# A graph network on one core: two fp16 parts for the last stage's weights and table rows, remainders for two sender tiles at once, and the finish spread over three engines

## The chip, the core and the metric

The kernel runs on one core of a Trainium2 chip. The core has five engines with queues of their own: TensorE (PE in the profile) for matrix products, VectorE (DVE), ScalarE (ACT), GpSimd (POOL), and SyncE (SP), which here issues transfers. Each engine works through its program in order; an instruction that waits for a semaphore holds up all that stand behind it on the same engine. The metric is the device time of one execution in microseconds (us), the median of several.

## What is computed

Two graph layers over 6,250 nodes of 256 features and 206,250 edges, each followed by a residual and a layer norm. The last stage is the second layer and its norm:

```python
h = x @ W                      # 256 features
s, t = h @ a[:256], h @ a[256:]
e = exp(-leaky_relu(s[src] + t[dst], 0.2))         # one weight per edge
h_prime = segment_sum(e * h[dst], src) / segment_sum(e, src)
x = layernorm(x + relu(h_prime))
```

## The kernel before

The nodes are padded to 49 tiles of 128. Earlier stages compute attention within a node, count the edges between each pair of nodes (a dense table of counts in fp16), sum the first layer's messages by matrix products with these counts, and update the rows; the update also leaves a table row of 258 columns per node (the 256 features of h, then s and t, of which the first is overwritten by 1.0, so that one product gives the sum of the weights too). A flag is set if max |s|, |t| exceeds SPAN or if the edges are irregular; then a walk over single edges is taken instead (weigh_and_sum, the Else branches). It is not taken in the profiled execution.

The last stage (weigh_and_sum, from L1608) treats receivers in seven groups J of seven tiles. For a group it goes over all 49 sender tiles t. A weight is min(s_exp, t_cap) x count, where s_exp holds exp(-0.8 s) of all receivers on all partitions, and t_cap is exp(0.8 t); the factor exp(-t), t_scale, is put on the table rows. For each tile:

- VectorE makes 128 x 896 weights (weigh, L1813), in fp32;
- ScalarE rounds them to fp32r (round_high, L1910): the high part;
- VectorE subtracts (weights_low, L1821): the low part, the remainder;
- TensorE does, for each of the seven receiver tiles r, three products of 258 columns into accumulator r: high weights x high rows, high weights x low rows, low weights x high rows (products, L1965 to L1967), 21 matmuls a tile. The last two tiles of a group (four in the last group) are done receiver by receiver, so that the accumulators end one after another.

Weights have four slots (three for a stretch of tiles 20 to 28); free_block waits until a slot has been read. SP loads the counts seven tiles ahead by transposing transfers (load_counts, L1692).

Group 0 differs: beside the above, ScalarE rounds each table row tile (round_rows, L1890) and VectorE makes its remainder (rows_low, L1789), with ROWS_AHEAD = 4: at tile t ScalarE rounds row tile t + 4 behind the weights of tile t, and VectorE makes the remainder of row tile t + 3. s_exp is made in 13 parts of four tiles: TensorE spreads the sources' values over the partitions (spread_sources, L1953) and ScalarE takes the exponential (keep_spread, L1875). The first two parts come ahead of the group; part 2 + t/2 is spread on TensorE just before tile t, for even t up to 20, and kept by ScalarE at tile t + 2, between round_high and round_rows.

The finish of group J - 1 runs inside group J. ScalarE copies the seven accumulators out behind round_high of tile 1 (keep, L1904, KEEP = 1); this waits for TensorE's end of group J - 1. VectorE inverts the sums of weights ahead of tile 4 (invert, L1805 and L1807, FINISH = 4); then, one receiver tile every four sender tiles, it multiplies, adds the residual row and takes statistics (add_and_stats, L1764 to L1772), GpSimd takes the reciprocal root (L1939), and VectorE normalises two tiles later (normalise, L1776). SP stores the rows at tile 42. The last group's finish follows it, in four parts.

## Time and profile before

| | us |
|---|---|
| median of 3 runs | 2380.71 (2378.76 to 2385.51) |
| the profiled execution: its time | 2379.58 |
| its span in the profile | 2377.8 |
| TensorE busy, over the span | 2312.7 (97%) |
| VectorE busy | 1930.1 (81%) |
| ScalarE busy | 1028.3 (43%) |
| GpSimd busy | 607.1 (26%) |
| the last stage: first weights to the end | 1488.7 to 2377.8 |

Busy times count an instruction from start to end; on an engine, neighbouring instructions overlap a little, so the step from one start to the next is the better price of an instruction in a full queue. The end of a matmul is modelled. "Idle before" is the time that the engine stood still in front of an instruction, with what ended it behind the arrow. The granted clock of TensorE is a share of 2.4 GHz; it has two levels, 1.00 and 0.50 (1.2 GHz).

### The profile page before, as it was taken

To read this page: it belongs to the slowest core of one execution; us is meant where nothing else is said; L and a number is where in the kernel's file an instruction comes from. 1 tells how busy PE (TensorE), PEld (TensorE's weight loads), DVE (VectorE), ACT (ScalarE), POOL (GpSimd) and SP (SyncE) were. 2 spreads that over 40 slices of the span, in tenths; PEclk is the share of its full clock that TensorE was granted. 3 is DMA by queue.
4 is the path that set the end of the run, shared out by engine and by line. 5 is a ranking of instruction groups with operands and counts; after the bars stand their busy time and mean duration, and the time that the engine had idled before them with its cause. 6 is when DMAs were issued, how large, how long until landed. Compare 5 with 4: busy or idle time off the path is not lost.

```text
span 2377.8 us, 47113 instructions
## 1 busy us (share of the span) xinstructions
PE 2312.7 (97%) x16121; PEld 1779.3 (75%) x16121; DVE 1930.1 (81%) x3254; ACT 1028.3 (43%) x1880; POOL 607.1 (26%) x679
## 2 busy tenths in 40 slices
PE   7999979999999999899999998999999999999997
PEld 5777645555555555566666665999999999999997
DVE  8999977777777777577777775899989898989897
ACT  2444434444444444344444544554343334333433
POOL 5999911111111111244444331000000010101010
PEclk9999989999999999999999999999999999999999
DMA  2111033333333333511241101555646455554543
GB/s 80 49 46 46 33 111 144 129 152 127 147 137 136 145 127 154 201 32 63 78 124 61 62 32 56 132 133 96 125 92 123 92 105 110 98 117 94 125 91 85
DMA packets 416739, 243.02 MB, mean 102 GB/s; under 512 B 333872, under 2 KB 408368, under 8 KB 410320
## 3 DMA queue, kind: packets, MB, share of 16 engines
q1 hardware_dynamic: 408336, 231.40, 35.4%
q10 hardware_dynamic: 7056, 6.43, 0.8%
q0 software_dynamic: 1200, 3.28, 0.5%
q8 instruction: 87, 1.43, 0.2%
q14 instruction: 60, 0.49, 0.1%
HBM read 48.25 MB, written 112.48 MB: 68 GB/s over the span
## 4 chain that ended last, share of the span: by engine, by line
PE 47%; issue 35%; POOL 2%; DMA 1%; DVE 1%; SPq 0%; POOLq 0%; ACT 0%; ACTq 0%
PE b_pagg L1556 22%; PE u_hf L681 11%; PE u_mo L665 7%; PE b_pcounts L1567 6%; POOL d_rstd L1939 2%; PE u_tp L654 2%; PE u_tp L725 0%; DMA u_agg<-agg 0%; DMA e_pair<-in_pairs,e_idx_now 0%; SPq L613 0%; DVE b_lo_hot L1142 0%; DVE b_key_hot L1142 0%; SPq L172 0%; SPq L176 0%; DMA agg<-b_sums 0%
## 5 line engine op out<-in xcount | busy, mean ns | idle before, releaser
L1965 PE MATMUL d_acc<-d_rows_high,d_weights_high 128*128 128x258 f32 x2401 | 678.7, 283 | 7.2 <-DVE d_weights_low L1821 5.3
L1966 PE MATMUL d_acc<-d_rows_low,d_weights_high 128*128 128x258 f32 x2401 | 677.6, 282 | 0.0
L1967 PE MATMUL d_acc<-d_rows_high,d_weights_low 128*128 128x258 f32 x2401 | 677.1, 282 | 0.0
L1556 PE MATMUL b_pagg<-x_parts,b_counts 128*128 128x512 f16 x2401 | 550.0, 379 | 0.0
L1910 ACT CAST d_weights_high<-d_weights 128x896 fp32r<-128x896 f32 x343 | 324.4, 947 | 479.9 <-DVE d_weights L1813 253.9
L1965 PEld LDWEIGHTS d_acc<-d_rows_high,d_weights_high 128*128 128x128 f32 x2401 | 454.1, 189 | 7.9 <-issue 6.2
L1967 PEld LDWEIGHTS d_acc<-d_rows_high,d_weights_low 128*128 128x128 f32 x2401 | 454.1, 189 | 0.0
L1966 PEld LDWEIGHTS d_acc<-d_rows_low,d_weights_high 128*128 128x128 f32 x2401 | 454.1, 189 | 0.0
L1595 ACT CAST b_counts<-b_pcounts 128x784 f16<-128x784 f32 x392 | 299.9, 816 | 269.6 <-PE b_pcounts L1567 266.6
L1821 DVE TENSOR_TENSOR d_weights_low<-d_weights,d_weights_high 128x896 fp32r<-128x896 f32 x343 | 372.4, 1086 | 44.1 <-ACT d_weights_high L1910 42.7
L1556 PEld LDWEIGHTS b_pagg<-x_parts,b_counts 128*128 128x128 f16 x2401 | 224.3, 98 | 239.0 <-issue 1.1
L1813 DVE SCALAR_TENSOR_TENSOR d_weights<-d_s_exp,d_t_cap,d_counts 128x896 f32<-128x896 f16 (+1 forms) x343 | 392.2, 1145 | 10.7 <-issue 9.1
L1142 DVE TENSOR_TENSOR b_lo_hot<-b_nodes,b_ends 128x1024 bf16<-128x1024 f16 x392 | 269.8, 688 | 105.4 <-PE b_pcounts L1567 105.1
L1939 POOL TENSOR_TENSOR d_rstd<-d_var_eps,minus_half 128x1 f32<-128x1 f32 x49 | 64.0, 1306 | 831.4 <-DVE d_var_eps L1772 831.4
L1142 DVE TENSOR_TENSOR b_key_hot<-b_keys,b_ends 128x784 bf16<-128x784 f16 x392 | 221.2, 564 | 0.0
L1567 PEld LDWEIGHTS b_pcounts<-b_key_hot,b_lo_hot 128*128 128x128 bf16 x3136 | 164.5, 99 | 58.3 <-DVE b_key_hot L1142 13.2
L1567 PE MATMUL b_pcounts<-b_key_hot,b_lo_hot 128*128 128x98 bf16 x3136 | 177.7, 209 | 11.2 <-DVE b_key_hot L1142 11.2
L410 POOL TENSOR_TENSOR av_products<-scores,v 128x2048 f32<-128x2048 f32 x49 | 183.7, 3749 | 7.4 <-POOL scores L401 2.2
L681 PE MATMUL u_hf<-u_h2T,gru 128*128 128x448 f32 x448 | 180.0, 539 | 0.0
L1467 POOL COPY b_ends<-edge_ends 128x128 f16<-128x128 f16 x98 | 36.6, 399 | 534.6 <-DMA edge_ends<-edges_found 421.5
L817 POOL TENSOR_TENSOR u_rstd<-u_var_eps,minus_half 128x1 f32<-128x1 f32 x147 | 89.5, 617 | 293.1 <-DVE u_var_eps L855 293.0
L335 PE MATMUL p_x<-av_products,ident 128*128 128x256 f32 x588 | 140.5, 390 | 9.2 <-POOL av_products L412 8.8
(174 smaller groups left out, 2666.1 us busy)
## 6 DMA issues: line engine op xcount, KB each, us to landing
edge_counts<-b_counts SPq DMA_DIRECT2D x49, 1568.0 KB, 5.2
node_table<-u_table SPq DMA_DIRECT2D x7, 903.0 KB, 4.8
qx<-in_x SPq DMA_DIRECT2D x49, 128.0 KB, 2.0
x_table<-x_tile ACTq DMA_DIRECT2D x49, 128.0 KB, 1.7
agg<-b_sums SPq DMA_DIRECT2D x49, 128.0 KB, 3.3
u_x<-x_table SPq DMA_DIRECT2D x7, 896.0 KB, 5.2
u_agg<-agg SPq DMA_DIRECT2D x7, 896.0 KB, 7.3
u_nodes<-in_x SPq DMA_DIRECT2D x7, 896.0 KB, 5.2
```

The lines of the kernel that those rows point to most:

```text
L410: nc.gpsimd.tensor_tensor(av[:, q % 2], p_b, v_b, ALU.mult).then_inc(weighted, 1)
L681: last = nc.tensor.matmul(hf[:, use % 4, 0:HALF], w[:, k, col:col + P], src[:, k, half * HALF:(half + 1) * HALF], start=(k == 0), stop=(k ...
L1142: return nc.vector.tensor_tensor(pairs, numbers.rearrange("p (c b) -> p c b", b=2).unsqueeze(1).broadcast_to(shape), paired(values, shape[ ...
L1556: last = nc.tensor.matmul(pagg[:, o, :], c16[:, o, hi, :], x1_parts[:, hi].rearrange("p m d -> p (m d)"), start=(hi == 0), stop=(hi == TIL ...
L1567: ins = nc.tensor.matmul(pcnt[:, b % 2, j, 0:KEYS], lo1[:, b % 2, j, :], key1[:, b % 2, j, :], start=True, stop=True)
L1595: nc.scalar.copy(c16[:, k, :, rows].rearrange("p t (j w) -> p t j w", w=WINDOW), counted).then_inc(kept, 1)
L1813: nc.vector.scalar_tensor_tensor(out=wgt[:, slot(t), :], in0=s_exp[:, bass.ds(J * cols, cols)], scalar=t_cap[:, t:t + 1], in1=cnt[:, t % G ...
L1821: nc.vector.tensor_tensor(wl[:, slot(t), :], wgt[:, slot(t), :], wh[:, slot(t), :], ALU.subtract).then_inc(split, 1)
L1910: nc.scalar.copy(wh[:, slot(t), :], wgt[:, slot(t), :]).then_inc(rounded, 1)
L1965: nc.tensor.matmul(acc[:, r, 0:HT], a, high[:, t, :], start=(t == 0), stop=False)
L1966: nc.tensor.matmul(acc[:, r, 0:HT], a, low[:, t, :], start=False, stop=False)
L1967: return nc.tensor.matmul(acc[:, r, 0:HT], b, high[:, t, :], start=False, stop=(t == TILES - 1))
```

## The change

Only the last stage changes, with what it needs from the stages before.

- High and low parts of weights and of table rows are fp16 instead of fp32r. To stay in fp16's range the weights get a factor of 16 and the rows one of 32, through a bias of the exponentials. SPAN falls from 40 to 4, and the flag also looks at the sums of squares of W's columns (two squares and a sum on VectorE, one matmul, and a maximum over 384 instead of 128 elements).
- Tiles are grouped in units: tile 0 alone, then (1, 2), (3, 4) and so on, 25 units, with five slots for two tiles each. VectorE makes the weights tile by tile; ScalarE rounds a whole unit in one instruction, behind the weights of its last tile; VectorE subtracts a whole unit in one instruction, behind the weights of the next unit. In group 0 the row tiles are still handled tile by tile: in VectorE's program the remainder of row tile t + 3 follows weigh(t), and the unit's subtraction follows both; in ScalarE's program keep_spread and round_rows(t + 4) for both tiles follow the unit's rounding.
- The finish inside the next group: keep behind unit 1 as round_high's, invert ahead of unit 2; then GpSimd multiplies the seven receiver tiles by the inverted sums and adds the residual rows, one instruction each of 128 x 256; VectorE takes statistics for one tile in each of units 4 to 10 and the variances of all seven in unit 11; GpSimd takes the seven reciprocal roots in one instruction and multiplies the negated means by them; ScalarE normalises with scale and bias, two tiles a unit from unit 13. The last group's finish is as before.

The core of the diff:

```diff
-SPAN = 40.0
+SPAN = 4.0
+W_NORM = 2.0
+WEIGHT_SCALE = 16.0
+ROW_SCALE = 32.0
...
+        scale = SPAN / W_NORM ** 2
+        nc.vector.scalar_tensor_tensor(out=self.squares[:], in0=self.w1[:, 0, 0:D], scalar=scale, in1=self.w1[:, 0, 0:D],
+                                       op0=ALU.mult, op1=ALU.mult).then_inc(self.squared, 1)
+        nc.vector.scalar_tensor_tensor(out=self.junk, in0=self.w1[:, 1, 0:D], scalar=scale, in1=self.w1[:, 1, 0:D],
+                                       op0=ALU.mult, op1=ALU.mult).then_inc(self.squared, 1)
+        dve.wait_ge(self.squared, 2)
+        nc.vector.tensor_tensor(self.squares[:], self.squares[:], self.junk, ALU.add).then_inc(self.squared, 1)
+        dve.wait_ge(self.squared, 3)
...
+            pe.wait_ge(weights.squared, 3)
+            nc.tensor.matmul(tp[0:1, 0, P:P + D], c["ones"][:], weights.squares[:], start=True, stop=True)
...
-            nc.vector.tensor_reduce(wide[:, 0:1], tp[0:1, 0, 0:P], AX.X, ALU.max).then_inc(st_ends, 1)
+            nc.vector.tensor_reduce(wide[:, 0:1], tp[0:1, 0, 0:P + D], AX.X, ALU.max).then_inc(st_ends, 1)
...
-    slots = 4
+    slots = 5
+    units = [(0,)] + [(t, t + 1) for t in range(1, TILES, 2)]
+    UNITS = len(units)
...
-        high, low = sb("d_rows_high", [P, TILES, HT], F32R), sb("d_rows_low", [P, TILES, HT], F32R)
+        high = sb("d_rows_high", [P, TILES, HT], F16)
+        wgt = sb("d_weights", [P, slots, 2, cols])
+        low = sb("d_rows_low", [P, TILES, HT], F16)
...
-        wgt, wh, wl = sb("d_weights", [P, slots, cols]), sb("d_weights_high", [P, slots, cols], F32R), \
-            sb("d_weights_low", [P, slots, cols], F32R)
-
-        rd, rs = sb("d_rweights", [P, GROUP]), sb("d_rstd", [P, GROUP])
-        stats, mv, ve = sb("d_stats", [P, nc.vector.BN_STATS_DIM]), sb("d_mv", [P, GROUP, 2]), sb("d_var_eps", [P, GROUP])
+        wh, wl = (sb(f"d_weights_{s}", [P, slots, 2, cols], F16) for s in ("high", "low"))
...
-        KEEP = 1
-        FINISH = 4
-        APART = 4
-        THREES = 20
+        KEEP, INVERT, STATS, NORMAL, PER_UNIT = 1, 2, 4, 13, 2
...
+        def in_unit(t):
+
+            return (t + 1) // 2, (t + 1) % 2
+
+        def weights_of(which, t):
+            u, k = in_unit(t)
+            return which[:, u % slots, k]
+
+        def unit_of(which, u):
+            return which[:, u % slots] if len(units[u]) == 2 else which[:, u % slots, 1]
+
+        def free_unit(eng, sem, J, u, per_tile=False):
+
+            if u >= slots:
+                done = units[u - slots][-1] + 1 if per_tile else u - slots + 1
+                eng.wait_ge(sem, J * (TILES if per_tile else UNITS) + done)
...
+            def stats_of(J, r):
+
+                n = J * GROUP + r + 1
+                dve.wait_ge(added, n)
+                nc.vector.bn_stats(stats[:, r, :], y[:, r, 0:D]).then_inc(stats_ready, 1)
+                hold(dve, stats_ready, NORMS + n)
+                nc.vector.bn_aggr(mv[:, r, :], stats[:, r, :]).then_inc(mean_ready, 1)
+
+            def variances(J):
+                dve.wait_ge(mean_ready, NORMS + J * GROUP + GROUP)
+                nc.vector.tensor_scalar(shift[:], mv[:, :, 0], -1.0, None, ALU.mult).then_inc(negated, 1)
+                nc.vector.tensor_scalar(ve[:], mv[:, :, 1], EPS, None, ALU.add).then_inc(var_ready, GROUP)
...
-                def weights_low(J, t):
-                    dve.wait_ge(rounded, J * TILES + t + 1)
-
-                    free_block(dve, used, J, t)
-                    nc.vector.tensor_tensor(wl[:, slot(t), :], wgt[:, slot(t), :], wh[:, slot(t), :],
-                                            ALU.subtract).then_inc(split, 1)
+                def weights_low(J, u):
+                    dve.wait_ge(rounded, J * UNITS + u + 1)
+
+                    free_unit(dve, used, J, u, per_tile=True)
+                    nc.vector.tensor_tensor(unit_of(wl, u), unit_of(wgt, u), unit_of(wh, u), ALU.subtract).then_inc(split, 1)
 
                 def body(J, finish):
 
                     dve.wait_ge(s_ready, spreads if finish else FIRST)
-                    for t in range(TILES):
-                        if finish and t == FINISH:
+                    for u, tiles in enumerate(units):
+                        if finish and u == INVERT:
                             invert(J - 1)
-                        weigh(J, t)
-                        if not finish and t == 0:
-                            for m in range(ROWS_AHEAD - 1):
-                                rows_low(m)
-                            weights_low(J, 0)
-                        if t >= (1 if finish else 2):
-                            weights_low(J, t - 1)
-                        if not finish:
-                            if t + ROWS_AHEAD < TILES and (t + ROWS_AHEAD) % GROUP == 0:
-                                set_ones((t + ROWS_AHEAD) // GROUP)
-                            if t + ROWS_AHEAD - 1 < TILES:
-                                rows_low(t + ROWS_AHEAD - 1)
-
-                        r, late = divmod(t - FINISH - 2, APART)
-                        if finish and late == 0 and 0 <= r < GROUP:
-                            add_and_stats(J - 1, r)
-                        if finish and late == 2 and 0 <= r < GROUP:
-                            normalise(J - 1, r)
-                    weights_low(J, TILES - 1)
+                        for t in tiles:
+                            weigh(J, t)
+                            if not finish and t == 0:
+                                for m in range(ROWS_AHEAD - 1):
+                                    rows_low(m)
+                            if not finish:
+                                if t + ROWS_AHEAD < TILES and (t + ROWS_AHEAD) % GROUP == 0:
+                                    set_ones((t + ROWS_AHEAD) // GROUP)
+                                if t + ROWS_AHEAD - 1 < TILES:
+                                    rows_low(t + ROWS_AHEAD - 1)
+                            if not finish and t == 0:
+                                weights_low(J, 0)
+                        if u >= (1 if finish else 2):
+                            weights_low(J, u - 1)
+                        if finish and STATS <= u < STATS + GROUP:
+                            stats_of(J - 1, u - STATS)
+                        if finish and u == STATS + GROUP:
+                            variances(J - 1)
+                    weights_low(J, UNITS - 1)
...
-                def round_high(J, t):
-                    act.wait_ge(weighted, J * TILES + t + 1)
-
-                    free_block(act, used, J, t)
-                    nc.scalar.copy(wh[:, slot(t), :], wgt[:, slot(t), :]).then_inc(rounded, 1)
+                def round_high(J, u):
+                    act.wait_ge(weighted, J * TILES + units[u][-1] + 1)
+
+                    free_unit(act, used, J, u, per_tile=True)
+                    nc.scalar.copy(unit_of(wh, u), unit_of(wgt, u)).then_inc(rounded, 1)
+
+                def normal(J, r):
+
+                    if r == 0:
+                        act.wait_ge(shifted, J + 1)
+                    nc.scalar.activation(y[:, r, 0:D], y[:, r, 0:D], ACT.Identity, bias=shift[:, r:r + 1],
+                                         scale=rs[:, r:r + 1]).then_inc(ready, 1)
 
                 def body(J, finish):
-                    for t in range(TILES):
-                        round_high(J, t)
-                        if finish and t == KEEP:
+                    for u, tiles in enumerate(units):
+                        round_high(J, u)
+                        if finish and u == KEEP:
                             keep(J - 1)
-                        if not finish:
+                        if finish:
+                            for r in range(PER_UNIT * (u - NORMAL), PER_UNIT * (u - NORMAL + 1)):
+                                if 0 <= r < GROUP:
+                                    normal(J - 1, r)
+                            continue
+                        for t in tiles:
                             if t == 0:
                                 for m in range(2, ROWS_AHEAD):
                                     round_rows(m)
                             if late_spread(t - 2):
                                 keep_spread(act, late_spread(t - 2))
                             if t + ROWS_AHEAD < TILES:
                                 round_rows(t + ROWS_AHEAD)
...
-            nc.scalar.activation(t_cap[:], c["st"][:, :, 1], ACT.Exp, scale=1.0 - ALPHA).then_inc(exp_t, 1)
-            nc.scalar.activation(t_scale[:], c["st"][:, :, 1], ACT.Exp, scale=-1.0).then_inc(exp_t, 1)
+            nc.scalar.activation(t_cap[:], c["st"][:, :, 1], ACT.Exp, bias=c["scales"][:, 0:1], scale=1.0 - ALPHA).then_inc(exp_t, 1)
+            nc.scalar.activation(t_scale[:], c["st"][:, :, 1], ACT.Exp, bias=c["scales"][:, 1:2], scale=-1.0).then_inc(exp_t, 1)
...
+            with pool.If(flag == 0):
+                with pool.Fori(0, GROUPS - 1) as J:
+                    pool.wait_ge(inverted, 2 * J + 2)
+                    pool.wait_ge(xm_in, 16 * J + 16)
+                    for r in range(GROUP):
+                        nc.gpsimd.tensor_tensor(y[:, r, 0:D], y[:, r, 0:D], rd[:, r:r + 1].broadcast_to([P, D]),
+                                                ALU.mult).then_inc(divided, 1)
+                    for r in range(GROUP):
+                        pool.wait_ge(divided, J * GROUP + r + 1)
+                        nc.gpsimd.tensor_tensor(y[:, r, 0:D], y[:, r, 0:D], xm[:, r, 0:D], ALU.add).then_inc(added, 1)
+                    pool.wait_ge(var_ready, LAST_NORMS + J * GROUP + GROUP)
+                    nc.gpsimd.tensor_tensor(rs[:], ve[:], c["half"][:].broadcast_to([P, GROUP]), ALU.pow).then_inc(rstd_ready, GROUP)
+                    pool.wait_ge(rstd_ready, LAST_NORMS + J * GROUP + GROUP)
+                    pool.wait_ge(negated, J + 1)
+                    nc.gpsimd.tensor_tensor(shift[:], shift[:], rs[:], ALU.mult).then_inc(shifted, 1)
```

## Rows read from the trace of the kernel before

**Rows 1.** Windows: length; busy (instructions) of PE, PEld, DVE, ACT, POOL; granted clock; DMA share, GB/s.

```profile
1740.00:1840.00 100.00, 100.00 (x841) 100.00 (x841) 94.94 (x119) 40.30 (x47) 9.92 (x7) 1.00 0.51 105
```

**Rows 2.** Timeline of ScalarE: start, duration, engine, line, operation, idle before.

```profile
1625.86 0.39 ACT L1904 ACTIVATE d_y<-d_acc 128x258 f32<-128x258 f32 x1 [0.33 <-PE d_acc L1967]
...
1748.67 0.39 ACT L1904 ACTIVATE d_y<-d_acc 128x258 f32<-128x258 f32 x1 [0.33 <-PE d_acc L1967]
...
2367.63 0.39 ACT L1904 ACTIVATE d_y<-d_acc 128x258 f32<-128x258 f32 x1 [1.03 <-PE d_acc L1967]
```

**Rows 3.** Timeline of VectorE late in group 0, one tile.

```profile
1609.84 0.48 DVE L1789 SCALAR_TENSOR_TENSOR d_rows_low<-d_y,d_t_scale,d_rows_high 128x258 fp32r<-128x258 f32 x1
1610.24 1.14 DVE L1813 SCALAR_TENSOR_TENSOR d_weights<-d_s_exp,d_t_cap,d_counts 128x896 f32<-128x896 f32 x1
1611.30 1.08 DVE L1821 TENSOR_TENSOR d_weights_low<-d_weights,d_weights_high 128x896 fp32r<-128x896 f32 x1
1612.30 1.14 DVE L1813 SCALAR_TENSOR_TENSOR d_weights<-d_s_exp,d_t_cap,d_counts 128x896 f32<-128x896 f32 x1
```

**Rows 4.** Timeline of TensorE in the counting stage.

```profile
499.85 2.97 PE L1556 MATMUL b_pagg<-x_parts,b_counts 128*128 128x512 f16 x13
```

**Rows 5.** The page's costliest groups: busy us, mean ns, idle before.

```profile
L1556 PE MATMUL b_pagg<-x_parts,b_counts 128*128 128x512 f16 x2401 | 550.0, 379 | 0.0
```

**Rows 6.** Timeline of VectorE, statistics of one receiver tile.

```profile
1635.12 0.43 DVE L1768 BATCH_NORM_STATS2 d_stats<-d_y 128x6 f32<-128x256 f32 x1
...
1635.87 0.15 DVE L1772 TENSOR_SCALAR d_var_eps<-d_mv 128x1 f32<-128x1 f32 x1
```

**Rows 7.** Timeline of VectorE where group 1 inverts the sums of group 0.

```profile
1628.12 0.17 DVE L1805 TENSOR_SCALAR d_rweights<-d_y 128x7 f32<-128x7 f32 x1
...
1628.44 1.12 DVE L1813 SCALAR_TENSOR_TENSOR d_weights<-d_s_exp,d_t_cap,d_counts 128x896 f32<-128x896 f16 x1
```

**Rows 8.** Timeline of the update stage, GpSimd beside VectorE.

```profile
1030.47 0.72 POOL L827 TENSOR_TENSOR u_x_plus_bias<-u_nodes,rows 128x256 f32<-128x256 f32 x1
1030.53 0.95 DVE L868 TENSOR_TENSOR u_attn<-u_x,u_agg 128x256 f32<-128x256 f32 x1
```

**Rows 9.** Single lines: count, durations min/median/max in ns, first and last start, forms.

```profile
L868 DVE TENSOR_TENSOR u_attn<-u_x,u_agg x49: 411/500/952, 985.9 to 1371.6; 128x256 f32<-128x256 f32 x49
...
L1939 POOL TENSOR_TENSOR d_rstd<-d_var_eps,minus_half x49: 547/1406/1493, 1636.1 to 2373.6; 128x1 f32<-128x1 f32 x49
```

**Rows 10.** Timeline of three engines in group 0, and a cast pair of ScalarE.

```profile
1505.38 1.05 PE L1953 MATMUL d_acc<-ident,s_and_t 128*128 128x128 f32 x8
...
1506.47 0.60 ACT L1875 ACTIVATE d_s_exp<-d_acc 128x512 f32<-128x512 f32 x1
...
1506.97 0.51 ACT L1890 ACTIVATE d_rows_high<-d_xmid,d_t_scale 128x258 fp32r<-128x258 f32 x1
...
1525.26 0.49 DVE L1789 SCALAR_TENSOR_TENSOR d_rows_low<-d_y,d_t_scale,d_rows_high 128x258 fp32r<-128x258 f32 x1 [0.89 <-ACT d_rows_high L1890]
...
1626.14 1.78 ACT L1910 CAST d_weights_high<-d_weights 128x896 fp32r<-128x896 f32 x2
```

**Rows 11.** Timeline of the stage's start.

```profile
1488.68 1.15 DVE L1813 SCALAR_TENSOR_TENSOR d_weights<-d_s_exp,d_t_cap,d_counts 128x896 f32<-128x896 f32 x1 [1.43 <-ACT d_s_exp L1875]
...
1491.65 1.08 DVE L1821 TENSOR_TENSOR d_weights_low<-d_weights,d_weights_high 128x896 fp32r<-128x896 f32 x1
...
1492.88 0.36 PE L1965 MATMUL d_acc<-d_rows_high,d_weights_high 128*128 128x258 f32 x1 [3.03 <-DVE d_weights_low L1821]
```

**Rows 12.** Windows behind and around TensorE's gaps, columns as in rows 1.

```profile
1494.00:1496.00 2.00, 2.00 (x11) 2.00 (x10) 2.00 (x4) 1.66 (x3) 0.00 (x0) 0.50 0.13 30
1496.00:1498.00 2.00, 2.00 (x17) 2.00 (x16) 2.00 (x3) 1.53 (x3) 0.00 (x0) 0.86 0.70 148
2355.00:2360.00 5.00, 2.70 (x23) 2.63 (x23) 1.44 (x4) 1.32 (x2) 0.00 (x0) 1.00 0.00 0
```

**Rows 13.** Groups of GpSimd by line, columns as in rows 5.

```profile
L1159 POOL DMA_INDIRECT e_pair<-in_pairs,e_idx_now x24 | 23.5, 980 | 18.1 <-POOL e_middle_now L1476 18.1
```

More of the change, by code:

```diff
@@ L1610, in weigh_and_sum @@
     cols = GROUP * P
-    slots = 4
+    slots = 5
+    units = [(0,)] + [(t, t + 1) for t in range(1, TILES, 2)]
+    UNITS = len(units)
+    assert TILES % 2 == 1 and UNITS % slots == 0
     with ExitStack() as tmp:
@@ L1933, in gpsimd, with rstd @@
             flag = pool.value_load(c["flag"][0:1, 0:1], min_val=0, max_val=1)
-            def rstds():
+            def rstd(J, r):
+                pool.wait_ge(var_ready, LAST_NORMS + J * GROUP + r + 1)
+                nc.gpsimd.tensor_tensor(rs[:, r:r + 1], ve[:, r:r + 1], c["half"][:], ALU.pow).then_inc(rstd_ready, 1)
+            with pool.If(flag == 0):
[13 more added lines that the diff above has]
+                    nc.gpsimd.tensor_tensor(shift[:], shift[:], rs[:], ALU.mult).then_inc(shifted, 1)
+                for r in range(GROUP):
+                    rstd(GROUPS - 1, r)
+            with pool.Else():
+                edge_walk_pool(nc, pool, walk, table, sums)
                 with pool.Fori(0, GROUPS) as J:
                     for r in range(GROUP):
-                        pool.wait_ge(var_ready, LAST_NORMS + J * GROUP + r + 1)
-                        nc.gpsimd.tensor_tensor(rs[:, r:r + 1], ve[:, r:r + 1], c["half"][:], ALU.pow).then_inc(rstd_ready, 1)
-            with pool.If(flag == 0):
-                rstds()
-            with pool.Else():
-                edge_walk_pool(nc, pool, walk, table, sums)
-                rstds()
+                        rstd(J, r)
         def spread_sources(pe, q):
```

40 lines of the change are left out of this document (23 added, 17 removed).

## The prediction

> **What bounds the kernel now.** I read the shares by slices first: the change touches only the last stage, from 1,488.7 us to the end, so the rest is looked at for what the edits add there. In the last stage's windows TensorE is busy all the time at the full granted clock and VectorE 95% of it [rows 1]: VectorE has little to spare. The copies out of the accumulators mark the ends of the groups of receivers: the first weight product starts at 1,488.68 [rows 11], the last copy of group 0 at 1,625.86, that of group 1 at 1,748.67, that of group 6 at 2,367.63 [rows 2]. So group 0 takes 137.2 us, groups 1 to 6 take 123.6 on average (an undisturbed one 122.8). 122.8 over 7 x 147 matmuls is 119.3 ns a matmul of 258 columns, where the columns alone at 2.4 GHz are 107.5: a sender tile (21 matmuls) is 2.51 us. VectorE spends 1.06 on a weight product, 1.00 on a remainder, 0.40 on a remainder of table rows, start to start [rows 3]: 2.06 a tile plus the finish. TensorE bounds the stage, VectorE follows closely, and the chain of waits shows little but TensorE there.
>
> **TensorE's part.** No fp16 matmul of 258 columns is in the trace. In the counting stage thirteen fp16 matmuls of 512 columns, each with weights of its own, take 2.97 us [rows 4]; less the last one's own 0.379 [rows 5] that is 216 ns each, 2.5 above the 213.3 of their columns. So 107.5 + 2.5 = 110.0 here at the best; the bound above is today's 119.3. I take 110.0, the fp16 row: 2.31 us a tile, 113.2 a group. The gain on offer is 9.6 us a group, 67 in all. It counts only where VectorE delivers.
>
> **VectorE's part, groups 1 to 6.** The remainders of two tiles become one instruction: 1.00 and 896 more elements at 1.03 ns (0.48 for 258 and 1.14 for 896 [rows 3]) make 1.93; the upper bound is two at 1.00. A unit of two tiles costs 2 x 1.065 + 1.93 = 4.06 instead of 4.13. Of the finish, adding and normalising leave VectorE; statistics and aggregate stay, 0.75 a tile (1,635.12 to 1,635.87 [rows 6]). A group sums to about 100 + 5 + 1 = 106, under 113: alone this would leave TensorE the bound. Two things take it back.
>
> First, GpSimd. It now does 14 operations of 256 elements per group, two inputs each, while VectorE runs back-to-back instructions with two SBUF inputs. In the update stage such a GpSimd operation takes 0.72; a two-input VectorE one that started 0.06 behind it took 0.95 [rows 8], where the shortest of its kind takes 0.41 and the longest 0.95 [rows 9]: 0.53 lost. GpSimd gets its turn between two VectorE instructions: its reciprocal roots in the last stage take 1.41 at the median, 0.55 at the least [rows 9], so a wait of one instruction. The two alternate; 14 cost between 0 and 0.53 each. I take 0.53 for 12 of them (two fall into statistics, with one input): 6.4 us a group. If GpSimd held VectorE to the end of its 0.72, each would cost 0.66, 12 x 0.13 x 6 = 9 us more in the sum; the 0.95 speaks for 0.53. The Trainium skill (SBUF — State Buffer, Who interferes with whom) has the harsher form: of a VectorE instruction with two SBUF inputs and a GpSimd one that reads SBUF, the second to start is blocked for the whole of the other.
>
> Second, the order at a group's start. ScalarE casts units 0 and 1, then copies the seven sums out, which needs TensorE's end of the group before; VectorE inverts before the weights of unit 2, and unit 1's remainders come behind those. So when TensorE ends a group only tile 0 is ready, 2.3 us of work. Before, the inversion stood at tile 4 and the remainders of tiles 0 and 1 were done by then, 5 us of work. Now, from TensorE's end: copy and inversion about 1.0 (0.39; 0.32 from 1,628.12 to 1,628.44 [rows 2, 7], signals), then unit by unit. Remainders of unit 10 are done after 1.0 + 10 x 4.06 + 6.4 + 7 x 0.75 = 53.3; TensorE still has tiles 19 to 48, 30 x 2.31 = 69.3. So a group takes 122.6, TensorE waiting early for VectorE, and VectorE's lead at the end of a group is lost at the next. Against 123.6: 1.0 x 6 = 6 us gained. Without any GpSimd loss, unit 1 decides: 5.2 + 48 x 2.31 + 1.8 for a restart at the low clock = 118, 28 us better in all.
>
> ScalarE's seven normalisations start 13 units in, under a cast load of 1.6 per 4.1 us: they cost nothing as long as the shift is there, some 8 us after the variances on VectorE. A root over seven columns (0.55 to 7 x 0.55) with two waits of an instruction fits.
>
> **Group 0, where the sum is decided.** Here VectorE also makes the remainder of each table row, which needs ScalarE's rounding of that row. Before, VectorE did for tile t: product t, remainders t-1, row t+3; ScalarE had rounded row t+3 behind tile t-1. Now, for a unit (t, t+1), VectorE does product t, row t+3, product t+1, row t+4, then the remainders of the unit before. But ScalarE rounds row t+4 only behind the cast of this same unit, and the cast waits for product t+1. So VectorE stands still for the whole cast, with the older remainders, for which TensorE waits, queued behind. Product 1.15, cast of the pair until ScalarE's next 1.6 (two take 1.78 [rows 10]), row 0.51, two signals of 0.06: 3.4 from the product's start instead of 1.06. A unit is 1.06 + 0.40 + 3.4 + 0.40 + 1.93 = 7.2; TensorE needs 4.6.
>
> The sources' exponentials (sums of sources on TensorE ahead of every second tile up to 20) make a second ring. ScalarE keeps them before it rounds row t+5, and waits for TensorE to finish the first tile of the unit before. Already now VectorE waits 0.89 for a rounded row at 1,525.26, and TensorE's sums take 1.05 [rows 10]. There the remainders stood ahead of the row. Now: remainders end, TensorE's first tile, sum 1.05, keeping 0.50, row 0.51, signals and drain 0.4, and only then VectorE's row. TensorE will have been idle about 5 us by then. After 3.03 idle at 1,492.88 it ran at a granted 0.50, that is 1.2 GHz; the 0.86 of 1,496 to 1,498 puts the rise at about 1,496.6, so some 3.6 us of work were done at the low clock. 2.30 of idle time between 2,355 and 2,360 left it at 1.00 [rows 11, 12]. So I take the tile at 17 x 0.215 (258 columns at 1.2 GHz) + 4 x 0.110 = 4.1 and not 2.3; from remainders to row 6.5, and the period is 6.5 + 0.40 + 3.4 + 0.40 + 1.93 + the signal = 12.7.
>
> Group 0 then: remainders of tile 0 end 4.45 after the start (4.05 now, from 1,491.65 + 1.08 [rows 11], and one row more); two units without ring, 5.26 each, and remainders 1.93: 16.9. Ten units at 12.7: 143.9. Ten at 7.2: 215.9. TensorE's last eight tiles: 18.5. Sum 234 against 137.2: 97 us lost. With the clock kept the ten units are 10.9 and the loss is 79.
>
> **The rest.** Three squares and sums on VectorE once (at most 3 x 0.5, in the update stage, where [rows 9] has 0.41 for the like), one more matmul, a maximum over 256 more elements (at 1.03 ns, 0.26) on the way to the stage's start, three fills at the kernel's start: 0 to 2 us, I take 0.3, for VectorE has gaps at most of these places. Counts are loaded as before, seven tiles ahead. The tail is the same.
>
> **Sum.** The profiled execution took 2,379.58 (span 2,377.8, 1.8 around it), 1.1 under the median, inside the runs' spread. 2,379.6 + 97 - 6 + 0.3 = 2,471; I forecast 2,471 for the median too.
>
> **Rivals.** (A) The forecast, chance 0.59; (A') with 0.66 lost per GpSimd operation, 2,480; 0.07. (B) GpSimd and VectorE don't meet, since GpSimd finds time between instructions, as its one-column roots do (no VectorE delay shows beside them): 28 less, 2,443; 0.12. Against it, the 0.95. (C) The clock stays up over the gaps: 18 less, 2,453; 0.08. The 2.30 gap speaks for it, the 3.03 against. (D) fp16 matmuls at today's 119.3: 30 x 21 x 9.3 ns = 5.9 a group, 35 more, 2,506; 0.05. (E) The other side: rounded rows don't hold VectorE in group 0, because ScalarE is far enough ahead; then VectorE's own work (49 x 1.065 + 49 x 0.40 + 24 x 1.93 + 1 = 119.1, and some 12 for the start and the end) gives 131 there, the groups stay at 122.6 or reach 118: 2,380 - 6 - 6 = 2,368, or 2,340. It decides from the point where a unit of group 0 costs less than about 5 us on average, not 7.2 to 12.7. The waits on rounded rows are short today, which speaks for it; the order of ScalarE's program speaks against: 0.06. (F) The change does not take this path: the bound for the fast branch falls from 40 to 4, and a flag would send the stage through single edges. With weights drawn at 0.05, s and t have a spread of about 0.05 x 16 x 0.05 x 16 = 0.64, so 4 is over six spreads away, and a column's square is about 0.64: 0.03. 1,600 tiles of edges at the 0.98 us that one gather's issue takes [rows 13] would be 1,570 in place of 889: over 3,000.
>
> **How the numbers follow.** Low end: B and half of C, 2,435. High end: A with half of D's 35 added, 2,490. That holds A, A', B and C: 0.86 before their own errors. About 0.3% (7 us) is what a measurement here can tell from no change. Faster 0.06 (E), same 0.03 (E with the loss halfway), slower 0.91.
>
> **What would show it.** In the new profile: group 0 ending near 1,489 + 234; VectorE idle before row remainders on ScalarE's rounded rows, some 2.3 us twenty times and 5.5 ten times; a granted clock near half in parts of 1,500 to 1,630; matmuls 110 ns apart where TensorE does not wait; GpSimd's products and sums taking 1.2 to 2 us, VectorE's products up to 1.6; groups 1 to 6 of 122 to 123. If VectorE is not idle before row remainders, group 0 was misread and the forecast falls; if GpSimd's operations are at 0.72 with VectorE's unchanged, B is right.

## The result and the profile after

The changed kernel takes 2,468.57 us (median, 2,467.13 to 2,469.87) where the kernel before takes 2,381.07 beside it: ratio 1.0371, 95% interval 1.0358 to 1.0384. The forecast was 2,471, slower.

The page of the changed kernel: busy times, the granted clock in 40 slices, and two groups of the last stage (busy us, mean ns | idle before).

```profile
span 2468.1 us, 45905 instructions
PE 2297.5 (93%) x16123; PEld 1641.0 (66%) x16123; DVE 1905.4 (77%) x2975; ACT 1018.3 (41%) x1754; POOL 705.6 (29%) x736
PEclk9999989999999999999999997789999999999999
...
L1857 DVE SCALAR_TENSOR_TENSOR d_weights<-d_s_exp,d_t_cap,d_counts 128x896 f32<-128x896 f16 (+1 forms) x343 | 400.5, 1204 | 4.6 <-issue 3.2
...
L1865 DVE TENSOR_TENSOR d_weights_low<-d_weights,d_weights_high 128x1792 f16<-128x1792 f32 (+1 forms) x175 | 357.5, 2046 | 0.0
```

The clock row dips to 7, 7 and 8 in three neighbouring slices of 61.7 us, from 1,481 to 1,666 us: most of group 0 lies in them. The ends of the groups are read, as in [rows 2], from ScalarE's last copy of groups 0, 1 and 6:

```profile
1731.95 0.39 ACT L1947 ACTIVATE d_y<-d_acc 128x258 f32<-128x258 f32 x1 [0.27 <-PE d_acc L2037]
...
1853.02 0.39 ACT L1947 ACTIVATE d_y<-d_acc 128x258 f32<-128x258 f32 x1 [0.28 <-PE d_acc L2037]
...
2457.54 0.39 ACT L1947 ACTIVATE d_y<-d_acc 128x258 f32<-128x258 f32 x1 [0.94 <-PE d_acc L2037]
```

The first weight product starts the stage:

```profile
1489.57 1.15 DVE L1857 SCALAR_TENSOR_TENSOR d_weights<-d_s_exp,d_t_cap,d_counts 128x896 f32<-128x896 f32 x1 [1.33 <-ACT d_s_exp L1918]
```

So the difference of the two profiled spans (2,468.1 - 2,377.8 = 90.3) splits like this:

| part | before | forecast | after |
|---|---|---|---|
| start of the stage | 1,488.68 | +0.3 | 1,489.57, +0.9 |
| group 0 | 137.2 | 234, +97 | 242.4, +105.2 |
| groups 1 to 6, each | 123.6 | 122.6, -6 in all | 120.9, -16.2 in all |
| after the last copy | 10.2 | 0 | 10.6, +0.4 |

**Group 0.** The waits of 1,488 to 1,732 us, by engine and line (total, times, longest):

```profile
DVE d_rows_low L1832 <- ACT d_rows_high L1933: 110.2, 33, 6.5
ACT d_s_exp L1918 <- PE d_acc L2023: 87.6, 11, 8.9
...
PE d_acc L2035 <- DVE d_weights_low L1865: 82.1, 22, 8.2
```

VectorE waits for ScalarE's rounded rows, ScalarE for TensorE's sums of sources, TensorE for VectorE's remainders: three waits in a circle. One turn of it, from the timeline (start, duration, engine, line; idle time before and its releaser in brackets):

```profile
1567.42 0.49 DVE L1832 SCALAR_TENSOR_TENSOR d_rows_low<-d_y,d_t_scale,d_rows_high 128x258 f16<-128x258 f32 x1 [6.42 <-ACT d_rows_high L1933]
...
1569.00 1.68 ACT L1953 CAST d_weights_high<-d_weights 128x1792 f16<-128x1792 f32 x1 [1.62 <-DVE d_weights L1857]
1570.59 0.51 ACT L1933 ACTIVATE d_rows_high<-d_y,d_t_scale 128x258 f16<-128x258 f32 x1
1571.13 0.49 DVE L1832 SCALAR_TENSOR_TENSOR d_rows_low<-d_y,d_t_scale,d_rows_high 128x258 f16<-128x258 f32 x1 [2.16 <-ACT d_rows_high L1933]
1571.54 2.02 DVE L1865 TENSOR_TENSOR d_weights_low<-d_weights,d_weights_high 128x1792 f16<-128x1792 f32 x1
...
1573.70 0.37 PE L2035 MATMUL d_acc<-d_rows_high,d_weights_high 128*128 128x258 f16 x1 [5.13 <-DVE d_weights_low L1865]
...
1578.17 1.72 PE L2023 MATMUL d_acc<-ident,s_and_t 128*128 128x128 f32 x8
...
1579.93 0.69 ACT L1918 ACTIVATE d_s_exp<-d_acc,log_scales 128x512 f32<-128x512 f32 x1 [8.83 <-PE d_acc L2023]
...
1580.51 0.50 ACT L1933 ACTIVATE d_rows_high<-d_y,d_t_scale 128x258 f16<-128x258 f32 x1
...
1581.05 0.49 DVE L1832 SCALAR_TENSOR_TENSOR d_rows_low<-d_y,d_t_scale,d_rows_high 128x258 f16<-128x258 f32 x1 [6.43 <-ACT d_rows_high L1933]
```

Read it downwards: cast, row, the 2.16 wait for that row, the older remainders, TensorE after 5.13 idle, one tile, the sums, the exponentials, the next row, and VectorE's 6.43 wait. A turn is 1,581.05 - 1,567.42 = 13.63 us for two tiles. The windows show the clock in it (the last three numbers: granted clock, DMA share, GB/s):

```profile
1574.00:1579.00 5.00, 5.00 (x25) 3.78 (x24) 0.62 (x1) 0.00 (x0) 0.00 (x0) 0.50 0.22 49
1580.00:1582.00 2.00, 2.00 (x20) 1.71 (x18) 0.95 (x2) 1.01 (x2) 0.00 (x0) 1.00 0.00 0
...
1660.00:1700.00 40.00, 27.64 (x245) 23.29 (x243) 28.95 (x31) 12.71 (x16) 0.00 (x0) 1.00 0.43 105
```

After 5.13 idle the whole first tile and the sums run at 0.50 (1.2 GHz). In the third stretch the sources are done, a turn is 7.1 us with TensorE's stops of about 2.3, and the clock stays at 1.00 in this stretch.

**Groups 1 to 6.** The start of group 1: VectorE, TensorE and GpSimd, and VectorE's remainders of unit 10.

```profile
1732.37 0.17 DVE L1848 TENSOR_SCALAR d_rweights<-d_y 128x7 f32<-128x7 f32 x1 [6.28 <-ACT d_y L1947]
...
1732.96 11.72 POOL L1999 TENSOR_TENSOR d_y<-d_y,d_rweights 128x256 f32<-128x256 f32 x7 [253.25 <-DVE d_rweights L1850]
...
1737.66 0.40 PE L2035 MATMUL d_acc<-d_rows_high,d_weights_high 128*128 128x258 f16 x1 [3.43 <-DVE d_weights_low L1865]
...
1740.36 2.43 DVE L1865 TENSOR_TENSOR d_weights_low<-d_weights,d_weights_high 128x1792 f16<-128x1792 f32 x1
...
1744.64 10.94 POOL L2003 TENSOR_TENSOR d_y<-d_y,d_xmid 128x256 f32<-128x256 f32 x7
...
1745.55 2.54 DVE L1865 TENSOR_TENSOR d_weights_low<-d_weights,d_weights_high 128x1792 f16<-128x1792 f32 x1
1748.02 0.41 DVE L1808 BATCH_NORM_STATS2 d_stats<-d_y 128x6 f32<-128x256 f32 x1
...
1748.64 3.21 DVE L1857 SCALAR_TENSOR_TENSOR d_weights<-d_s_exp,d_t_cap,d_counts 128x896 f32<-128x896 f16 x2
...
1760.07 2.21 DVE L1857 SCALAR_TENSOR_TENSOR d_weights<-d_s_exp,d_t_cap,d_counts 128x896 f32<-128x896 f16 x2
1762.20 2.02 DVE L1865 TENSOR_TENSOR d_weights_low<-d_weights,d_weights_high 128x1792 f16<-128x1792 f32 x1
...
1781.38 2.02 DVE L1865 TENSOR_TENSOR d_weights_low<-d_weights,d_weights_high 128x1792 f16<-128x1792 f32 x1
...
1783.46 0.28 PE L2035 MATMUL d_acc<-d_rows_high,d_weights_high 128*128 128x258 f16 x1
```

TensorE stands 3.43 us for unit 1's remainders. Beside GpSimd (until 1,755.6) a remainder pair takes 2.43 to 2.54 and two products up to 3.21; alone they take 2.02 and 2.21. The last row is TensorE's start on unit 10, just behind that unit's remainders and 0.24 behind the matmul before; from there it runs to the group's end without a stop. From 1,738 to 1,743 the clock is at 0.50; the second window, at the same place of group 6, behind a stop of 3.52, is at 1.00:

```profile
1738.00:1743.00 5.00, 5.00 (x25) 3.46 (x23) 5.00 (x4) 1.69 (x1) 5.00 (x4) 0.50 0.40 89
2343.00:2348.00 5.00, 4.59 (x43) 3.87 (x41) 5.00 (x4) 1.69 (x1) 5.00 (x4) 1.00 0.44 91
```

### The profile page after: what moved, and what is told of

It is laid out like the page before. It is cut to its first block, busy times and chain, and to the rows that moved or that the text cites. A ratio compares the mean times of both kernels' runs of the same rounds, so it can differ in the third digit from the quotient of the medians.

```text
span 2468.1 us, 45905 instructions
## 1 busy us (share of the span) xinstructions
PE 2297.5 (93%) x16123; PEld 1641.0 (66%) x16123; DVE 1905.4 (77%) x2975; ACT 1018.3 (41%) x1754; POOL 705.6 (29%) x736
## 3 DMA queue, kind: packets, MB, share of 16 engines
q10 hardware_dynamic: 7056, 6.43, 0.7%
## 4 chain that ended last, share of the span: by engine, by line
PE 72%; DVE 9%; issue 4%; ACT 1%; DMA 1%; SPq 0%; DVEq 0%; POOL 0%; POOLq 0%; ACTq 0%
PE b_pagg L1574 21%; PE u_hf L697 10%; PE d_acc L2035 9%; PE d_acc L2037 8%; PE d_acc L2036 8%; PE u_mo L681 7%; PE b_pcounts L1585 6%; DVE d_weights_low L1865 4%; DVE d_weights L1857 4%; PE u_tp L670 2%; ACT d_rows_high L1933 1%; PE d_acc L2023 1%; DVE d_rows_low L1832 0%; PE u_tp L741 0%; DMA u_agg<-agg 0%
## 5 line engine op out<-in xcount | busy, mean ns | idle before, releaser
L2035 PE MATMUL d_acc<-d_rows_high,d_weights_high 128*128 128x258 f16 x2401 | 673.3, 280 | 113.9 <-DVE d_weights_low L1865 111.6
L2036 PE MATMUL d_acc<-d_rows_low,d_weights_high 128*128 128x258 f16 x2401 | 672.5, 280 | 0.0
L2037 PE MATMUL d_acc<-d_rows_high,d_weights_low 128*128 128x258 f16 x2401 | 672.5, 280 | 0.0
L1953 ACT CAST d_weights_high<-d_weights 128x1792 f16<-128x1792 f32 (+1 forms) x175 | 289.7, 1655 | 473.9 <-DVE d_weights L1857 470.4
L1857 DVE SCALAR_TENSOR_TENSOR d_weights<-d_s_exp,d_t_cap,d_counts 128x896 f32<-128x896 f16 (+1 forms) x343 | 400.5, 1204 | 4.6 <-issue 3.2
L1865 DVE TENSOR_TENSOR d_weights_low<-d_weights,d_weights_high 128x1792 f16<-128x1792 f32 (+1 forms) x175 | 357.5, 2046 | 0.0
L2035 PEld LDWEIGHTS d_acc<-d_rows_high,d_weights_high 128*128 128x128 f16 x2401 | 240.1, 100 | 165.4 <-issue 105.7
L2037 PEld LDWEIGHTS d_acc<-d_rows_high,d_weights_low 128*128 128x128 f16 x2401 | 240.6, 100 | 36.1
L2036 PEld LDWEIGHTS d_acc<-d_rows_low,d_weights_high 128*128 128x128 f16 x2401 | 240.7, 100 | 34.0
L1999 POOL TENSOR_TENSOR d_y<-d_y,d_rweights 128x256 f32<-128x256 f32 x42 | 70.4, 1707 | 585.0 <-DVE d_rweights L1850 585.0
```

The source lines that it names most:

```text
L1857: nc.vector.scalar_tensor_tensor(out=weights_of(wgt, t), in0=s_exp[:, bass.ds(J * cols, cols)], scalar=t_cap[:, t:t + 1], in1=cnt[:, t % G ...
L1865: nc.vector.tensor_tensor(unit_of(wl, u), unit_of(wgt, u), unit_of(wh, u), ALU.subtract).then_inc(split, 1)
L1953: nc.scalar.copy(unit_of(wh, u), unit_of(wgt, u)).then_inc(rounded, 1)
L2035: nc.tensor.matmul(acc[:, r, 0:HT], a, high[:, t, :], start=(t == 0), stop=False)
L2036: nc.tensor.matmul(acc[:, r, 0:HT], a, low[:, t, :], start=False, stop=False)
L2037: return nc.tensor.matmul(acc[:, r, 0:HT], b, high[:, t, :], start=False, stop=(t == TILES - 1))
```

## The experiments

Each was timed beside the kernel before on the same chip; the ratio is to that, with its 95% interval. A group's length is taken between last copies, group 0 from the first weight product; one length for "groups" is the mean of groups 1 to 6.

**e1: the ring alone undone.** ScalarE keeps each block of exponentials a unit later.

```diff
-                            if late_spread(t - 2):
-                                keep_spread(act, late_spread(t - 2))
+                            if late_spread(t - 4):
+                                keep_spread(act, late_spread(t - 4))
```

> The changed kernel, but ScalarE keeps each block of the sources' exponentials one unit of two tiles later. My theory: in group 0 VectorE waits 6.4 us in ten units because the row that it needs stands on ScalarE behind these exponentials, and these behind TensorE's first tile of the unit before. With the block kept a unit later that sum has long been made, the wait goes, and a unit should take 7.1 us as the later units of group 0 do, not 13.6: ten times 6.5, so 65 us less, 2,404, group 0 178 instead of 243. The 2.2 us waits for a row behind the cast stay. Rival, that VectorE waits for ScalarE's work as such and not for the order: no more than 10 us less, 2,459 or above. Rival, that the low clock and not the order makes the unit long: the clock stays at 0.7 and the unit above 10 us.

2,402.82 us, 1.0091 [1.0074, 1.0108]; group 0 177.8. VectorE's waits of e1 from 1,488 to 1,622 us:

```profile
DVE d_rows_low L1832 <- ACT d_rows_high L1933: 39.5, 19, 2.2
```

and its window of 1,500 to 1,600:

```profile
1500.00:1600.00 100.00, 77.83 (x646) 65.65 (x647) 69.38 (x75) 41.41 (x54) 0.00 (x0) 0.93 0.48 102
```

The 6.4 us wait is gone, the 2.2 is left 19 times in that stretch, and the clock follows (0.74 in the same stretch of the changed kernel). So the order was the cause and the clock its consequence. Both rivals fall.

**e2: the rows alone put first.** In group 0, from unit 1 on, ScalarE rounds a unit's rows ahead of its cast.

```diff
                     for u, tiles in enumerate(units):
+                        if not finish and u > 0:
+                            for t in tiles:
+                                if t + ROWS_AHEAD < TILES:
+                                    round_rows(t + ROWS_AHEAD)
                         round_high(J, u)
```

> The changed kernel, but ScalarE rounds the two table rows of a unit of group 0 ahead of that unit's cast instead of behind it. My theory: the 2.2 us waits (about 23) go. The exponentials are then kept behind the cast, so the row behind them is that of the next unit, and the ring through TensorE gets one cast more of room. With that the stage worked out instruction by instruction gives 152 us for group 0, 92 less: 2,377. If the ring kept its 6.4 us as it is, only 23 times 2.2, 50 less: 2,418. Rival, that ScalarE's amount of work and not the order holds VectorE: within 10 us of 2,468.

2,376.35 us, 0.9982 [0.9972, 0.9991]; group 0 152.4. Moving the two roundings of a unit brings back 92 us, more than the 2.2 us waits (22 in group 0), because the exponentials now stand behind the cast and the ring has room. What is left of the wait is 23.9 us, 11 times.

**e3: both edits.**

> The changed kernel with both edits: the rows of a unit rounded ahead of its cast, and the exponentials kept one unit later. My theory: neither wait is left, group 0 is set by VectorE's own work (about 119 us and the start), 134 us, and groups 1 to 6 keep their 121: 110 less, 2,359, which is under the 2,381 of the kernel before. Rival, a third wait takes their place (counts that arrive late, a weight buffer that comes free late): group 0 above 145 us and the time above 2,370.

2,359.19 us, 0.9907 [0.9891, 0.9924]; group 0 134.6, groups 1 to 6 unchanged at 120.9. The waits on rounded rows in e3:

```profile
DVE d_rows_low L1832 <- ACT d_rows_high L1933: 5.1, 9, 0.6
```

and its window of 1,500 to 1,600 us:

```profile
1500.00:1600.00 100.00, 100.00 (x886) 89.16 (x885) 95.36 (x105) 53.40 (x69) 0.00 (x0) 0.97 0.73 141
```

Group 0's loss against the kernel before is wholly these two waits: with both gone TensorE is busy throughout this window, and group 0 is 2.5 us shorter than there.

**e4: fp16 alone.** The stage of the kernel before, with these tiles and the scales:

```diff
-        high, low = sb("d_rows_high", [P, TILES, HT], F32R), sb("d_rows_low", [P, TILES, HT], F32R)
+        high, low = sb("d_rows_high", [P, TILES, HT], F16), sb("d_rows_low", [P, TILES, HT], F16)
...
-        wgt, wh, wl = sb("d_weights", [P, slots, cols]), sb("d_weights_high", [P, slots, cols], F32R), \
-            sb("d_weights_low", [P, slots, cols], F32R)
+        wgt, wh, wl = sb("d_weights", [P, slots, cols]), sb("d_weights_high", [P, slots, cols], F16), \
+            sb("d_weights_low", [P, slots, cols], F16)
```

> One part of the change alone: weights and table rows as two fp16 parts with their scales, but the last stage in the order of the kernel before, with remainders for one tile at a time, four and three buffers and the whole finish on VectorE. My theory: TensorE's matmul falls from 119.3 to 110 ns, nothing else moves, and VectorE with 49 times 2.06 us and the finish of 12 to 14 becomes the bound at 115 to 117 us a group; group 0 131: 36 less than the kernel before, 2,346. Rival, that TensorE's gain is not had because VectorE had no room: groups stay at 123, 2,375 to 2,381. Rival, that VectorE or ScalarE take longer or shorter to write fp16 than 32 bits: the product and the remainder leave 1.06 and 1.00 us.

2,331.02 us, 0.9788 [0.9772, 0.9804]; group 0 129.4, groups 116.9 (the first five 116.3, the last 120.3). The lengths came as expected; the total of 2,346 did not follow from them (137.2 - 131 and six times 123.6 - 116 are 52, not 36; measured 49). VectorE's products and remainders kept their 1.06 and 1.00 from start to start:

```profile
1739.08 1.15 DVE L1833 SCALAR_TENSOR_TENSOR d_weights<-d_s_exp,d_t_cap,d_counts 128x896 f32<-128x896 f16 x1
1740.14 1.09 DVE L1841 TENSOR_TENSOR d_weights_low<-d_weights,d_weights_high 128x896 f16<-128x896 f32 x1
1741.14 1.15 DVE L1833 SCALAR_TENSOR_TENSOR d_weights<-d_s_exp,d_t_cap,d_counts 128x896 f32<-128x896 f16 x1
```

So the fp16 part of the change gains 49 us alone, and everything else in it costs 137 beside that (2,468 to 2,331).

**e5: e3 with the inversion a unit later** (`INVERT` 3).

> The kernel of e3_both (2,359) with VectorE's inversion one unit later (ahead of unit 3 and not of unit 2), so that unit 1's remainders are made ahead of it. My theory of groups 1 to 6 says that a group loses 3.6 us of waiting and 2.7 at the low clock at its start because unit 1's remainders stand behind the inversion, and that VectorE, slowed by GpSimd, is the next bound right behind it: then the start mends little, 121 to 120 a group, 8 less, 2,351. Rival, that only the start decides: groups fall by 6.4 to 114.6, 2,321. Rival, that GpSimd alone decides: nothing changes.

2,340.91 us, 0.9842 [0.9827, 0.9857]; groups 117.7. Between the theory's 119.9 and the rival's 114.6: unit 1's remainders are no longer late, but in five of the six groups TensorE stops 16 us into the group, for unit 4's remainders. The timeline of e5, 19 us into group 1:

```profile
1638.78 0.28 PE L2039 MATMUL d_acc<-d_rows_high,d_weights_high 128*128 128x258 f16 x1 [2.80 <-DVE d_weights_low L1865]
```

The expectation left out that the later inversion also moves VectorE's row of units up against TensorE's end: unit 4's remainders are done 18.9 us into group 1, in the changed kernel 22.4.

**e6: the changed kernel, its offload to GpSimd undone.**

```diff
             def stats_of(J, r):
 
                 n = J * GROUP + r + 1
+                dve.wait_ge(inverted, 2 * J + 2)
+                dve.wait_ge(xm_in, 16 * J + 16)
+                nc.vector.scalar_tensor_tensor(out=y[:, r, 0:D], in0=y[:, r, 0:D], scalar=rd[:, r:r + 1],
+                                               in1=xm[:, r, 0:D], op0=ALU.mult, op1=ALU.add).then_inc(added, 1)
...
-                    for r in range(GROUP):
-                        nc.gpsimd.tensor_tensor(y[:, r, 0:D], y[:, r, 0:D], rd[:, r:r + 1].broadcast_to([P, D]),
-                                                ALU.mult).then_inc(divided, 1)
```

(and GpSimd's loop of sums in the same way.)

> The changed kernel with one part undone: the finish's product and sum are one VectorE instruction per tile again (as in the kernel before), and GpSimd keeps the roots and the shift alone. My theory: the 14 GpSimd operations delay 12 VectorE instructions of a group by 0.43 us, 5.1 in all, and the seven instructions that come back cost 0.48, 3.4 in all; so the offload bought nothing, and without it a group takes 119.6 instead of 121: 10 less, 2,459. Rival, that the offload does relieve VectorE: groups 3.4 longer, 2,489. Rival, that the start alone decides: within 3 us of 2,468.

2,457.39 us, 1.0323 [1.0309, 1.0338], 11 less than the changed kernel; groups 119.2. The same units of group 1 as above, now without GpSimd beside them, and TensorE's last wait in the group:

```profile
1740.18 2.21 DVE L1861 SCALAR_TENSOR_TENSOR d_weights<-d_s_exp,d_t_cap,d_counts 128x896 f32<-128x896 f16 x2
1742.31 2.02 DVE L1869 TENSOR_TENSOR d_weights_low<-d_weights,d_weights_high 128x1792 f16<-128x1792 f32 x1
1744.25 0.47 DVE L1809 SCALAR_TENSOR_TENSOR d_y<-d_y,d_rweights,d_xmid 128x256 f32<-128x256 f32 x1
...
1780.92 0.28 PE L2031 MATMUL d_acc<-d_rows_high,d_weights_high 128*128 128x258 f16 x1 [0.49 <-DVE d_weights_low L1869]
```

The offload takes more from VectorE than it gives. TensorE still waits last for unit 10's remainders, 49.6 us into the group and not 51.5: VectorE's chain sets the group here too.

**e8 and e9: the start of a group mended.** On e3: `KEEP` 2, `INVERT` 4, `STATS` 8, `NORMAL` 17; e8 has the product and sum on VectorE as in e6, e9 on GpSimd.

> The kernel of e3_both (2,359) with the finish's product and sum on VectorE and the start of a group mended: copies out of the accumulators behind ScalarE's cast of unit 2, inversion ahead of unit 4, statistics from unit 8, normalisations from unit 17. My theory: then TensorE has three more tiles ready when it ends a group, nothing is left that holds it, and a group takes 7 times 147 matmuls of 110 ns and no more, 113.3: 46 less, 2,313, under the 2,331 of e4_fp16. Rival, that VectorE is the bound by its sum: 49 times 1.065, 24.5 times 1.95, the finish 8.5: 109, and group lengths of 115 or more show a cost that I don't know.

> As e8_start, but with the finish's product and sum on GpSimd as in the changed kernel. My theory: VectorE loses 5.1 us a group to GpSimd and saves 3.4; with the start mended VectorE's sum of 111 stays under TensorE's 113.3, so the loss is hidden: 2,313 to 2,315, the same as e8_start within 0.2%. Rival, that the loss still reaches TensorE: 115 a group or more, 2,325.

e8: 2,323.99 us, 0.9770 [0.9757, 0.9784], groups 115.0. e9: 2,338.74, 0.9829 [0.9816, 0.9842], groups 117.5. Both missed; a new wait took a share. VectorE's waits of 1,625 to 2,310 us in e8 (in e9 they are 35.0 too):

```profile
DVE d_weights L1861 <- DMA d_counts<-edge_counts: 35.0, 9, 6.5
```

and e8's timeline around the first of them, SyncE's queue and VectorE:

```profile
1689.71 1.22 SPq L1722 DMA_TRANSPOSE d_counts<-edge_counts  x1
1701.19 0.40 SPq L1741 DMA_DIRECT2D out_rows<-d_y  x1
...
1702.40 17.91 SPq L1722 DMA_TRANSPOSE d_counts<-edge_counts  x9
...
1710.44 1.15 DVE L1861 SCALAR_TENSOR_TENSOR d_weights<-d_s_exp,d_t_cap,d_counts 128x896 f32<-128x896 f16 x1 [5.66 <-DMA d_counts<-edge_counts]
```

SyncE issues the store of the finished tiles ahead of the counts of tile 42. With the normalisations four units later that store waits until 1,701.19, and no counts leave the queue after those of 1,689.71; VectorE then waits 5.66 for its counts.

**e10, e11 and e12: the store's tiles in time.** e10 is e8 with `STATS` 4 and `NORMAL` 13; e11 is e8 with four normalisations a unit; e12 is e11 with the product and sum on GpSimd.

> As e8_start (2,324), but statistics from unit 4 and normalisations from unit 13, as in the changed kernel. In e8_start VectorE stood 5.7 to 6.6 us late in a group for its counts: SyncE's queue holds them behind the store of the group before, which waits for the last normalisation. My theory: with the finish four units earlier the store finds its tiles ready, the counts come in time, VectorE keeps its lead into the next group, and the groups are 113.3 each: 11 less, 2,312. Rival, that the counts' transfers themselves are too slow for TensorE's faster pace: the waits on counts stay, 2,320 or more.

> As e8_start (2,324), statistics from unit 8 and normalisations from unit 17 as there, but four normalisations per unit and not two, so that the last ends two units (8 us) sooner and the store before the counts of tile 42 finds its tiles ready. By my theory the same 2,312 as e10_early within 5 us; by the rival of slow transfers 2,320 or more.

> As e11_four, but with the finish's product and sum on GpSimd as in the changed kernel: the one difference between the two is the offload. VectorE loses some 12 times 0.43 to 0.53 us (5 to 6 a group), and saves 3.4. My theory: VectorE's sum of 111 stays under TensorE's 113.3, but the loss falls into the first ten units, where the lead over TensorE is three tiles, 6.9 us, so most of it is covered: 1 to 2 us a group at most over e11_four, 2,312 to 2,324. Rival, that nothing reaches TensorE: within 3 us of e11_four. Rival, that the offload relieves VectorE: below e11_four by 5 or more.

e10: 2,316.76 us, 0.9730 [0.9716, 0.9743]. e11: 2,313.94, 0.9722 [0.9708, 0.9735]. e12: 2,316.95, 0.9730 [0.9716, 0.9743]. In e11 the store leaves 6.5 us sooner, and the lists of VectorE's waits of e10 to e12 have none on counts any more: e11 is 10 us below e8 and e12 22 below e9. So the rival of slow transfers falls; e10 came in 5 us above its 2,312, e11 and e12 within what was expected. The store in e11:

```profile
1694.65 0.40 SPq L1741 DMA_DIRECT2D out_rows<-d_y  x1
...
1695.86 24.27 SPq L1722 DMA_TRANSPOSE d_counts<-edge_counts  x13
```

Five of the six groups are within 0.4 of 113.3, the 1,029 matmuls at 110 ns; the third is 115.5: TensorE stands 2.06 us in it, 2.0 us after its start, and the trace shows nothing that it waited for; why stays open. In e12 the remainder pairs still stretch (min, median, max ns; e11, then e12):

```profile
L1869 DVE TENSOR_TENSOR d_weights_low<-d_weights,d_weights_high x175: 1083/2021/2042, 1490.9 to 2283.5; 128x1792 f16<-128x1792 f32 x168, 128x896 f16<-128x896 f32 x7
```

```profile
L1865 DVE TENSOR_TENSOR d_weights_low<-d_weights,d_weights_high x175: 1083/2025/2550, 1490.5 to 2288.7; 128x1792 f16<-128x1792 f32 x168, 128x896 f16<-128x896 f32 x7
```

but only 3 us come through, within the runs' spread: the loss is there and the lead covers most of it. Between e8 and e9, where the counts come late, the same difference is 15 us. e11 is 2.8% faster than the kernel before and 6.3% faster than the changed one, with all its fp16 and pairing.

## Why the prediction was right, step by step

**TensorE at 110 ns: right.** In the ring's fast part matmuls step by 0.11 us, and e11's groups are 113.3 against the forecast's 113.2. Rival D (119.3) falls.

**Group 0, the mechanism: right, shown by e1 to e3.** Both waits stand where the text put them: behind the cast (2.16, forecast 2.3) and in the ring through the sources' sums (6.4, forecast 5.5). VectorE's waits add up to 110 us, where 20 times 2.3 and 10 times 5.5 gave 101. Without the two, group 0 is 134.6: rival E had 131.

**Group 0, the size: 8 us short.** The term that was mis-sized is the turn of the ring, 12.7 against 13.6. The first tile ran wholly at the low clock (1,573.70 to 1,578.17 = 4.47, forecast 4.1 with 17 slow matmuls of 21), the sums behind it too (to 1,579.73 = 1.56, forecast 1.05 at the full clock), and keeping took 0.58 to the next start instead of 0.50. Together 0.96 a turn, some 9 us in ten turns. So rival C (the clock stays up) is wrong here: against 2.31 and 1.05 at the full clock the low one cost 2.7 a turn, by this estimate 27 in all.

**GpSimd against VectorE: right in kind, its effect on a group too large.** By the means of the page, products lost 343 x (1,204 - 1,147) ns = 19.6 us and remainders 175 x 2,046 - 168 x 2,020 - 7 x 1,084 ns = 11.1, so 5.1 a group instead of 6.4 (undelayed values from the undisturbed rows). Twelve VectorE instructions a group were delayed, as forecast, but by 0.43 on average and not 0.53: the 0.53 of [rows 8] is the largest single loss. GpSimd's sum took 0.72 at the least and up to 2.51 behind a remainder pair. The Trainium skill (SBUF — State Buffer, Summary: rules for kernel authors) has the second instruction to issue blocked until the first finishes: GpSimd's side agrees; on VectorE's no instruction lost the whole 0.72 of an undisturbed sum. That left rival A' without its 0.66 as well. Statistics cost 0.62 a tile from start to start (1,748.02 to 1,748.64), not 0.75.

**Groups 1 to 6: the account held, two terms were off.** The remainders of unit 10 end at 1,783.4, 51.5 after TensorE's end at 1,731.9, where the text had 53.3 (1.3 of GpSimd and 0.9 of statistics less); with 30 x 2.31 that gives 120.8, measured 120.9. The clock behind TensorE's stop at unit 1 does not set the length: behind the same stop of 3.4 to 3.5 some 26, 15 and no matmuls step at 0.215 in groups 1, 2 and 6, and these take 121.1, 120.7 and 120.8. With the offload undone VectorE's chain gives 51.5 - 5.1 + 3.4 = 49.8 and 119.1 for the group, measured 49.6 and 119.2 (e6). So the offload as a whole costs 1.8 us a group. What the delay alone costs, which rival B put at 4.6, no run shows, for e6 also puts the seven instructions back on VectorE; nor does one show the other bound, unit 1's start at 118, by itself. That B's condition is false, the stretched instructions show.

**The sum.** +105 - 16 + 1.3 where I had +97 - 6 + 0.3 (the stage starts between 1,485.5 and 1,489.6 in the runs, so the last term says little). Two errors of 8 and 10 us of opposite sign left the total 2.4 us off. The forecast was right in sign and cause; that it was also this close is partly luck. By the list of rivals "slower" had a chance of 0.94, not the 0.91 that stands in the text.

## What to carry to other kernels

When instructions are merged into larger units, write down for each in-order engine what stands behind the merged one, and follow it around all engines until it closes: here the rounding of two rows of 0.5 us, put behind a cast, cost 92 us, and moving it ahead cost nothing. GpSimd was not free help here: beside it VectorE's instructions lost 5.1 us a group, more than the 3.4 they were spared. Such work belongs where VectorE has a lead, and the lead has to be made first, at the start of a group. Try the parts of a change singly; fp16 alone gave 49 of the 67 us of the best version, and the rest paid only after its orders were mended.

## What the runs showed of the hardware beside that

How much VectorE lost went with what GpSimd was doing: beside the products with a broadcast column remainder pairs took 2.43 instead of 2.02, beside the sums of two full tiles 2.54. And TensorE's clock: the length of the last stop does not tell it. Of the stops of 2.33 us in group 0 of the changed kernel, those that end from 1,669 to 1,705 left it at 1.00, while behind those at 1,654.7 and 1,711.6 some 15 matmuls went at the step of 1.2 GHz. In e5 some 15 did so behind the stops of 2.8 to 2.9 us in groups 1, 4 and 6 and none in groups 2 and 5. Behind each stop of 5.13 us in the ring the clock was low.
